# Turned rows kept in memory between the two halves of a grouped feed-forward network, with other PSUM banks and a split layer norm

## The diff under test

The normalised rows are no longer stored as they are. After the first half has turned and split a batch, both parts (`xn_t1`, high and low, 512 KB each) are stored, and the second half loads them into `xn_t2` or `xn_t1` in turns, instead of loading the rows and turning and splitting them again. In the second half the share products alternate between banks 0 and 1 (before: bank 0), and the second down product goes to bank 3 (before: bank 5, which the even gate products use too). The layer norm of a finished batch is done in two steps: its statistics and the store of its rows ahead of the next batch's first gate product, its application behind that product; before, both came behind the second gate product. The loads of the partial sums and of the turned rows have places of their own in the list.

```diff
-        xn2_d = nc.dram_tensor("xn2_scratch", [T, D], F32)
+        xt_d = nc.dram_tensor("xn_t_scratch", [2, B, P, KT * S], F32)
...
-                banks.plan(("share", b, half, jl), (7, 0)[half])
+                banks.plan(("share", b, half, jl), (7, jl % 2)[half])
...
-                banks.plan(("down", b, half, i), ((5, 5), (7, 5))[half][i % 2])
+                banks.plan(("down", b, half, i), ((5, 5), (7, 3))[half][i % 2])
...
-                def fetch_normalised(b):
-                    sp.wait_ge(xn2_stored, 16 * (b + 1))
-                    if b < 2:
-                        sp.wait_ge(x_moved[b], 32 * len(range(b, B, 4)))
-                    else:
-                        for i in range(ST):
-                            bank, filled, emptied, n = banks.at("turn", b - 2, i)
-                            sp.wait_ge(filled, n + 1)
-                    sp.run.dma_start(xl[b % 2], xn2v[b]).then_inc(xl_loaded[b % 2], 16)
+                def fetch_turned(b):
+                    sp.wait_ge(xt_stored, 32 * (b + 1))
+                    if b:
+                        key = ("gate_up", b - 2, 1, JH - 1) if b >= 2 else ("gate_up", B - 1, 0, JH - 1)
+                        bank, filled, emptied, n = banks.at(*key)
+                        sp.wait_ge(filled, n + 1)
+                    for c in range(2):
+                        sp.run.dma_start(xn_t2[b % 2][c][:, :, :].bitcast(F32), xt_d[c, b].rearrange("p (k n) -> p k n", k=KT)
+                                         ).then_inc(xt_loaded[b % 2], 16)
...
# first half, ScalarE, turn_x
                             act.wait_ge(filled, n + 1)
+                            act.wait_ge(xt_stored, 32 * b)
                             act.run.copy(xn_t1[0][:, :, i * P:(i + 1) * P],
...
# first half, VectorE, normalise
                                 dve.wait_ge(filled, n + 1)
-                                dve.wait_ge(xn2_stored, 16 * b)
...
# first half, the DMA queue
-                            fetch_normalised(0)
-                            fetch_normalised(1)
+                            fetch_turned(0)
                         elif name == "normalise":
-                            sp.wait_ge(xn_ready, b + 1)
-                            sp.run.dma_start(xn2v[b], xn2[:, :, :]).then_inc(xn2_stored, 16)
                             if b == B - 1:
                                 fetch_partial(0)
                                 fetch_partial(1)
+                        elif name == "router":
+                            for t in range(ST):
+                                bank, filled, emptied, n = banks.at("turn_x", b, t)
+                                sp.wait_ge(emptied, n + 1)
+                            for c in range(2):
+                                sp.run.dma_start(xt_d[c, b].rearrange("p (k n) -> p k n", k=KT),
+                                                 xn_t1[c][:, :, :].bitcast(F32)).then_inc(xt_stored, 16)
...
# the second half's list
-                order2 = [("turn", 0)]
+                order2 = [("fetch", 1)]
                 for b in range(B):
+                    if b:
+                        order2.append(("statistics", b - 1))
                     order2.append(("gate_up", b, 0))
-                    if b + 1 < B:
-                        order2.append(("turn", b + 1))
-                    order2.append(("gate_up", b, 1))
                     if b:
                         order2.append(("complete", b - 1))
-                    order2 += [("gate_up", b, 2), ("fetch", b + 2), ("gate_up", b, 3)]
+                    order2 += [("gate_up", b, 1), ("gate_up", b, 2), ("fetch_sum", b + 2)]
                     if b:
                         order2.append(("queries", b - 1))
-                    order2 += [("gate_up", b, 4), ("gate_up", b, 5)] + [("down", b, i) for i in range(ST)]
-                order2 += [("complete", B - 1), ("queries", B - 1)]
+                    order2 += [("gate_up", b, 3), ("gate_up", b, 4), ("gate_up", b, 5), ("fetch", b + 2)] + [("down", b, i) for i in range(ST)]
+                order2 += [("statistics", B - 1), ("complete", B - 1), ("queries", B - 1)]
...
# second half, TensorE
-                        if name == "turn":
-                            for i in range(ST):
-                                ...
-                                for k in range(KT):
-                                    ins = pe.run.transpose(bank_t[bank][:, k * P:(k + 1) * P],
-                                                           xl[b % 2][:, i, k * P:(k + 1) * P], ident[:, :])
-                        elif name == "gate_up":
-                            for i in range(ST):
-                                bank, filled, emptied, n = banks.at("turn", b, i)
-                                pe.wait_ge(emptied, n + 1)
+                        if name == "gate_up":
+                            pe.wait_ge(xt_loaded[b % 2], 32 * (b // 2 + 1))
                             gate_up_pe(b, 1, at[0], xn_t2[b % 2])
...
# second half, ScalarE and VectorE: the copy and the subtraction of "turn" go
-                                act.run.copy(xn_t2[b % 2][0][:, :, i * P:(i + 1) * P],
-                                             bank_t[bank].rearrange("p (k n) -> p k n", k=KT)).then_inc(xt2_high, 1)
...
-                                dve.run.tensor_tensor(xn_t2[b % 2][1][:, :, i * P:(i + 1) * P],
-                                                      bank_t[bank].rearrange("p (k n) -> p k n", k=KT),
-                                                      xn_t2[b % 2][0][:, :, i * P:(i + 1) * P].bitcast(F32),
-                                                      ALU.subtract).then_inc(emptied, 1)
...
# second half, VectorE; GpSimd's power and the store of the rows go with "statistics" too
-                        elif name == "complete":
-                            xb = xp[b % 3]
+                        elif name == "statistics":
                             for i in range(ST):
                                 bank, filled, emptied, n = banks.at("down", b, 1, i)
                                 dve.wait_ge(emptied, n + 1)
-                            norm_statistics(xb, ST)
+                            norm_statistics(xp[b % 3], ST)
+                        elif name == "complete":
+                            xb = xp[b % 3]
                             dve.wait_ge(ln_inverse, norm_base + b)
```

More of the change, by code:

```diff
@@ L184, in build_program @@
             x2v = x2_d[:, :].rearrange("(b t p) d -> b p t d", p=P, t=ST)
-            xn2v = xn2_d[:, :].rearrange("(b t p) d -> b p t d", p=P, t=ST)
             ogr = of_group[:, :, :].rearrange("e g i -> e (g i)")
@@ L387, in build_program @@
                 pad, lag0, dskip = ht[0:CH, 0:P], ht[0:CH, P:P + 8], ht[0:CH, P + 8:P + 9]
-                xl = x_t[0:2]
                 xp = [us[:, :, :, :].rearrange("p t h c -> p t (h c)"), hsq[:, :, :, :].rearrange("p t h c -> p t (h c)"), x_t[2]]
@@ L393, in build_program @@
                 stage2_loaded = [signal(f"stage2_loaded{i}") for i in range(len(stages2))]
-                xl_loaded = [signal(f"xl_loaded{i}") for i in range(2)]
+                xt_loaded = [signal(f"xt_loaded{i}") for i in range(2)]
                 xp_moved = [signal(f"xp{i}_loaded_then_stored") for i in range(3)]
@@ L429, in build_program @@
                 kpad_stored = signal("kpad_stored")
-                xn2_stored = signal("xn2_stored")
+                xt_stored = signal("xt_stored")
                 setup_zeroed = signal("setup_zeroed")
@@ L1059, in build_program @@
                 q3_stored = [signal(f"q3_stored{i}") for i in range(2)]
-                xt2_high = signal("xt2_high")
-                order2 = [("turn", 0)]
+                order2 = [("fetch", 1)]
                 for b in range(B):
+                    if b:
+                        order2.append(("statistics", b - 1))
                     order2.append(("gate_up", b, 0))
-                    if b + 1 < B:
-                        order2.append(("turn", b + 1))
-                    order2.append(("gate_up", b, 1))
                     if b:
                         order2.append(("complete", b - 1))
-                    order2 += [("gate_up", b, 2), ("fetch", b + 2), ("gate_up", b, 3)]
+                    order2 += [("gate_up", b, 1), ("gate_up", b, 2), ("fetch_sum", b + 2)]
                     if b:
                         order2.append(("queries", b - 1))
-                    order2 += [("gate_up", b, 4), ("gate_up", b, 5)] + [("down", b, i) for i in range(ST)]
-                order2 += [("complete", B - 1), ("queries", B - 1)]
+                    order2 += [("gate_up", b, 3), ("gate_up", b, 4), ("gate_up", b, 5), ("fetch", b + 2)] + [("down", b, i) for i in range(ST)]
+                order2 += [("statistics", B - 1), ("complete", B - 1), ("queries", B - 1)]
                 norm_base = next(norms)
@@ L1079, in build_program @@
                 for name, b, *at in order2:
-                    if name == "turn":
```

(26 more changed lines are left out.)

## What the kernel has to compute

```python
x = x + xattn0(_layernorm(x), ctx)                 # first attention
x = x + ffn0(_layernorm(x))                        # the network of this change
x = x + xattn1(ctx, ctx, _layernorm(x))            # its queries are the next layer norm, turned
x = x + ffn1(_layernorm(x))

def ffn0(x):                                       # 4096 rows, 512 columns, 8 groups of 192
    ...
    w_tg = jnp.einsum('tk,tkg->tg', top_val, onehot)
    gu = gate_up_proj[dominant_experts]
    dn = down_proj[dominant_experts]
    h = jnp.einsum('th,goh->tgo', x, gu)
    gate, up = jnp.split(h, 2, axis=-1)
    act = jax.nn.silu(gate) * up
    y = jnp.einsum('tgi,ghi->tgh', act, dn)
    return jnp.einsum('tg,tgh->th', w_tg, y)
```

## Where the time went without the edit

| | before |
|---|---|
| median of 3 runs | 2300.62 us (2298.52 to 2307.03) |
| the profiled execution's own time | 2303.52 us |
| its span | 2301.8 us |
| TensorE matmul busy | 2110.8 us (92%) |
| VectorE busy | 1428.1 us (62%) |
| ScalarE busy | 779.0 us (34%) |
| in 1200 to 1300 us of the span: matmul busy, VectorE busy | 92.73 us, 50.14 us |
| in the same stretch: granted TensorE clock, memory traffic | 1.00 of full speed, 73 GB/s |

### Profiler output for the unedited kernel

The page is one execution under the profiler, slowest core; times in us unless marked ns, Lnnn a source line. Parts: engine busy times, 40 slices in busy tenths (PEclk is TensorE's granted clock), DMA queues, the critical chain, the costliest instruction groups (busy, mean ns, idle before and its releaser), DMA issues. The chain is left out here.

```text
span 2301.8 us, 36198 instructions
## 1 busy us (share of the span) xinstructions
PE 2110.8 (92%) x14438; PEld 1828.2 (79%) x14438; DVE 1428.1 (62%) x2819; ACT 779.0 (34%) x1484; POOL 590.8 (26%) x443
## 2 busy tenths in 40 slices
PE   5899999999999999879999999869999897988997
PEld 3788888888888889768888888757767777666887
DVE  4566677677667776545554444447886675684564
ACT  2343334334443333122222122135444454222332
POOL 1222222222222222100000000047675560002453
PEclk7589999999999999989999999989999996999999
DMA  2111111111111110411222221164453344224565
GB/s 75 60 46 43 38 38 38 38 38 38 38 38 38 38 38 31 136 46 56 74 74 67 68 68 65 37 236 124 133 156 119 122 153 163 78 98 159 146 160 85
DMA packets 106889, 189.54 MB, mean 82 GB/s; under 512 B 13474, under 2 KB 34018, under 8 KB 105698
## 3 DMA queue, kind: packets, MB, share of 16 engines
q1 hardware_dynamic: 99330, 170.13, 22.4%
q0 software_dynamic: 7392, 17.11, 3.7%
HBM read 119.33 MB, written 67.95 MB: 81 GB/s over the span
## 5 line engine op out<-in xcount | busy, mean ns | idle before, releaser
L1331 PE MATMUL psum<-kv,toep 128*128 128x288 f32 x1280 | 328.6, 419 | 42.1 <-ACT yx L1379 24.3
L1331 PEld LDWEIGHTS psum<-kv,toep 128*128 128x128 f32 x1280 | 249.4, 196 | 118.8 <-ACT yx L1379 30.4
L162 PE MATMUL psum<-xn_t_h,w_gate_h 128*128 128x256 f32 x768 | 234.1, 305 | 19.4 <-DVE xn_t_l L1153 5.5
L983 POOL TENSOR_SCALAR_AFFINE_SELECT operands<-operands 128x512 f32<-128x512 f32 x128 | 83.7, 654 | 603.3 <-ACT operands L733 603.2
L163 PE MATMUL psum<-xn_t_l,w_up_h 128*128 128x256 f32 x768 | 218.3, 284 | 0.0
L162 PE MATMUL psum<-xn_t_h,w_up_h 128*128 128x256 f32 x768 | 218.3, 284 | 0.0
L164 PE MATMUL psum<-xn_t_h,w_gate_l 128*128 128x256 f32 x768 | 218.1, 284 | 0.0
L163 PE MATMUL psum<-xn_t_l,w_gate_h 128*128 128x256 f32 x768 | 217.8, 284 | 0.0
L164 PE MATMUL psum<-xn_t_h,w_up_l 128*128 128x256 f32 x768 | 217.5, 283 | 0.0
L639 PE MATMUL psum<-operands 128*128 128x33 f32 x1536 | 211.6, 291 | 0.0
L639 PEld LDWEIGHTS psum<-operands 128*128 128x128 f32 x1536 | 197.2, 205 | 16.8 <-issue 5.8
(11 more groups left out here) (299 smaller groups left out, 5065.7 us busy)
## 6 DMA issues: line engine op xcount, KB each, us to landing
toep<-ssm_padded_scratch SPq DMA_DIRECT2D x64, 256.0 KB, 3.5
kx<-in_ctx_pairs SPq DMA_DIRECT2D x32, 384.0 KB, 4.2
x_scratch<-x_all SPq DMA_DIRECT2D x21, 512.0 KB, 2.8
x_all<-in_x SPq DMA_DIRECT2D x16, 512.0 KB, 3.8
operands<-in_ctx_t SPq DMA_DIRECT2D x16, 512.0 KB, 4.9
xn_scratch<-xn SPq DMA_DIRECT2D x16, 512.0 KB, 2.8
x_all<-xn_scratch SPq DMA_DIRECT2D x16, 512.0 KB, 4.4
xn_t_scratch<-operands SPq DMA_DIRECT2D x16, 512.0 KB, 2.9
```

What stands on the lines that cost most here:

```text
L162: pe.run.matmul(out, lhs[0], rhs[0], start=first, stop=False)
L983: pool.run.affine_select(out=diag, in_=diag, compare_op=ALU.is_ge, fill=0.0, base=0, pattern=[[0, 2], [0, 2], [1, P]], channel_multiplier= ...
L1331: ins = pe.run.matmul(out, w[:, (o - k) * P:(o - k + 1) * P], pairs, start=(k == 0), stop=(k == o))
```

## Timing with the edit

Faster: a run takes 2.9% less time than it did.

| | before | after |
|---|---|---|
| median of 4 runs | 2303.82 us (2298.52 to 2308.54) | 2236.09 us (2234.09 to 2240.63) |
| ratio, 95% interval | | 0.9709 (0.9679 to 0.974) |
| span of the profiled execution | 2301.8 us | 2232.4 us |
| second half of the network, first share product to first product of the next stage | 1005.89 to 1507.8 us | 997.43 to 1443.2 us |

A forecast was written before the change was run, and what follows sets the result against it. The prediction took the matmul engine to bound the second half, with waits for the vector engine; 31 us of waits, 14 of transposes and 6 at the half's start made 51 us, so 2250 us, between 2236 and 2270.

The forecast's parts named there:

- The pace-setter: Second half of the first network: the matmul engine, busy about 92%, sets the pace and otherwise waits for the vector engine.
- Waits for the vector engine: Second half: share waits of 23.2 us and gate waits of about 13 us; 31 of these 36 us counted as won.
- the share wait: Second half: 23.2 us in 15 places for a share product's unemptied single bank; a second bank was to help.
- The down product's bank: Second half: gate products wait about 13 us in 15 places; a bank no gate product uses was to help.
- Transposes: Second half: eight transposes a batch leave the matmul engine, 0.87 us of issue each batch, 14 us over sixteen batches.
- The half's start: Start of the second half: a 5.47 us wait for turned rows, then slow products; 6 us counted as won.
- Added traffic: One megabyte stored and one loaded per batch, asked for most of a batch ahead, should stay hidden; 512 KB land in 4.9 us.
- The forecast way to a slower kernel: First half: scalar engine waits for the previous batch's store; 4.9 us gaps in sixteen batches lose 78 us, 2328 us; slower 0.02.

## Afterwards

### Why the prediction was right in its mechanism and short in its sum

The main cause of the gain: in the second half of the network the matmul engine stood still or did extra work for 3.68 us of every batch (30.74 us before, 27.06 after), and now it runs without a gap. The work was the eight transposes (0.87 us); the stops were for a PSUM bank that the vector engine had not yet emptied, 1.71 us ahead of the fourth share product and 1.10 us behind the down products. Over 15 batches that is 55 us, and 7.7 us come from the half's start (12.45 us from the last down product to the first share product before, 4.79 after). Together 63 us; the whole half, from the last down product of the first half to the next stage, is 63.8 us shorter. The medians differ by 67.7 us.

The forecast was 51 us: 2250 us, between 2236 and 2270. The measured 2236.09 us stands 0.09 us inside the lower end, and that it is not below is luck: the four runs go from 2234.09 to 2240.63 us.

- **The pace-setter** was said to be the matmul engine, waiting for the vector engine. Right: it went from 92.73 to 100.00 us busy in a stretch of 100, at the same clock of 1.00.
- **Waits for the vector engine**: 36 us were counted and 31 credited, as some waiting was expected to come back elsewhere. This is the step that failed, in size. Nothing came back: in a stretch of 100 us the vector engine is busy for 52 us, and between the start of the half and the last batch's layer norm the matmul engine has no wait. And the recorded waits were too small a measure: 0.87 and 1.55 us a batch are 1.03 and 1.71 us by the distance of starts, with 0.07 us more behind the first, where the next products start late. 15 x 2.81 = 42 us, so the term was 11 us short. With only the loads of turned rows left of the change, and banks, layer norm and queries as before, the batch was 2.81 us longer again.
- **Who earned them**: the prediction gave the share wait to the second share bank and named the layer norm as help. With one share bank alone put back the kernel took 2237.63 us, the same 27.06 us a batch. With the layer norm in one piece and one share bank the gap was back at 1.71 us a batch (2266.43 us); with two banks 0.46 us were left (2242.44 us), as the query transposes then waited some 0.26 us for their rows. In these two kernels the query transposes stood at their old place, behind the fourth share product; with the layer norm in two steps they stand ahead of it, which gives the vector engine another 0.87 us. It had 1.93 us to spare there with one share bank, so by the trace the layer norm in two steps is enough by itself for this wait, and the second share bank is its substitute, not its partner.
- **The down product's bank**: right. With bank 5 put back each batch was 1.10 us longer (2257.67 us).
- **Transposes**: 14 us were predicted, 0.87 us for eight. The figure was right: with eight transposes more in each batch the kernel grew by 0.87 us a batch (2253.94 us). The way to it was not, as 1.03 us less a tail of 0.27 us is 0.76; 0.87 is the distance of starts over the eight (0.91 us, less the 0.04 without them).
- **The half's start**: 6 us besides the transposes, measured 7.7 less the 0.9 of the first batch's own transposes, 6.8.
- **Added traffic**: said to be hidden, and it is. The first half's last down product starts at 992.64 us after and 993.44 before, though the traffic of 400 to 500 us rose from 38 to 54 GB/s. The forecast way to a slower kernel did not happen.
- **What was overlooked**: the query transposes move forward by one gate product. With the layer norm split this is free. With it in one piece, and the queries left at the new place, they waited 3.27 us a batch, the mean granted clock of 1200 to 1300 us fell to 0.95, and the kernel took 2307.49 us, no faster than before.
- **What is not the change's**: 4.8 us of the difference of the spans lie behind the network, from the first product of the next stage to the end (794.0 us before, 789.2 after). The code there is the same; over the kernels run here it took 788.8 to 794.4 us, the highest in one of the variants. So it counts as scatter, and it is most of what is left of the 67.7 us above the 63.

The loads that give the change its name are the smaller part. With them alone, and banks, layer norm and queries as before, the ratio to the time before was 0.9891 (0.9856 to 0.9926), some 24 us; the remaining two thirds come from the banks and the layer norm.

The Trainium skill (Perfetto Trace Analysis, section "Matmuls") advises to let independent groups of matmuls rotate through PSUM banks, so that one is emptied while the next is filled. The runs here agree where the emptying engine is late: one share bank instead of two cost 1.25 us a batch with the layer norm in one piece. They show nothing gained, 0.00 us, where that engine is in time.

### What to carry to other kernels

Measure a gap of the matmul engine by the distance between starts, not by the recorded wait: each stop here cost at least 0.16 us more than its wait, and eight transposes 0.87 us, not eight times their listed 0.27. When a wait names a bank, look in the reader's own timeline for what made it late; moving that round trip (here statistics first, application a product later) can do the same as another bank, which is then free for something else. And look at every stage that the diff moves: a stage put earlier needs its producer earlier too, or, as here with the layer norm in one piece, all that the rest won is lost.

### What the runs showed of the hardware that was not expected

The waits that hurt the clock were longer than those of before. With waits of 0.87 and 1.55 us a batch the granted clock stayed at 1.00 from 1200 to 1300 us. With the layer norm in one piece and the queries left at their new place there was one wait of 3.27 us a batch, and it was 0.95; with a second wait of 0.9 us as well it was 0.90. In a batch that came back slow the granted clock was 0.50 for the 4 us from 1226.6 us on, and the products behind the wait started 0.64 us apart per triple instead of 0.36. That is the lower of the two levels, 1.2 instead of 2.4 GHz.

The length of the wait alone does not decide it. In the kernel with the one wait, of its fifteen waits of 3.2 to 3.3 us nine were followed by slow products and six were not, with a granted clock of 1.00 in the 4 us from 1291.7 us on. With the second wait of 0.9 us in each batch fourteen of fifteen were followed by slow products. With the one wait alone these cost some 1.24 us a batch on average, besides the wait. Why some waits left the clock as it was is not shown.
